# Output projection of a decoder block run inside the attention's engine programs

### Which function is being tuned?

```python
def _L0_attn_ref(x, wq, wk, wv, wo):
    b, s, _ = x.shape
    q = (x @ wq).reshape(b, s, N_HEADS, HEAD_DIM).transpose(0, 2, 1, 3)
    ...
    scores = jnp.einsum('bhqd,bhkd->bhqk', q, k) / HEAD_DIM ** 0.5
    causal = jnp.tril(jnp.ones((s, s), dtype=bool))
    scores = jnp.where(causal[None, None], scores, -jnp.inf)
    probs = jax.nn.softmax(scores, axis=-1)
    out = jnp.einsum('bhqk,bhkd->bhqd', probs, v)
    out = out.transpose(0, 2, 1, 3).reshape(b, s, DIM)
    return out @ wo
...
x = x + _L0_attn_ref(_layernorm(x, axis=-1), L0_attn_wq, L0_attn_wk, L0_attn_wv, L0_attn_wo)
x = x + _L0_xattn_ref(_layernorm(x, axis=-1), ctx_2048, ...)
x = x + _L0_ffn_ref(_layernorm(x, axis=-1), L0_ffn_Wg, L0_ffn_w1, L0_ffn_w2)
```

### Which lines change?

- The projection's instructions are appended to the attention's five programs; the stage of its own is gone, and with it one boundary.
- No new large buffers: the split weight lies in `at_qst`, the raw weight and x in `k`, the split row tiles in `at_qs`, the accumulators in the score banks `at_ring`.
- `wo` is loaded by 8 transfers in steps 29 to 32, its split and that of the first four row tiles are put at the end of step 33 on ScalarE and VectorE. The first x tiles are loaded in step 33, the others after the last step.
- ScalarE's and GpSimd's waits go by `attn_done` for each pair of tiles. GpSimd takes the inverse deviation once for four tiles instead of once for each, and the mean is no longer copied by GpSimd.
- At the attention's start five memsets move from GpSimd to VectorE, and GpSimd stacks q before k.

```diff
@@ -394,6 +395,19 @@
         m_loaded = [s.sem(f"at_m_loaded{i}") for i in range(4)]
         raw_moved = [s.sem(f"at_raw_moved{i}") for i in range(2)]
         passed_pool, passed_dve, passed_sp = (s.sem("at_passed_" + n) for n in ("pool", "dve", "sp"))
+        wo = [x[:].rearrange("p u h g c -> p (u h g c)").rearrange("p (k n) -> p k n", n=D) for x in qst]
+        left = t["k"][:].rearrange("p a c -> p (a c)").rearrange("p (k n) -> p k n", n=D)
+        wo_raw, x_in = left[:, 0:KD, :], [left[:, KD + c, :] for c in range(CH)]
+        ah, al = ([qs[i][:, c // 2, 2 * (c % 2):2 * (c % 2) + 2, :].rearrange("p h n -> p (h n)")
+                   .rearrange("p (k n) -> p k n", n=P) for c in range(CH)] for i in range(2))
+        y = ring
+        st6 = s.sb("op_st6", [P, CH, 6])
+        mv = s.sb("op_mv", [P, CH, 2])
+        ve = s.sb("op_ve", [P, NT])
+        op = {n: s.sem("op_" + n) for n in ("wo_loaded", "wo_hi", "wo_lo", "hi", "lo", "y_ready", "x1_done", "stats",
+                                            "moments", "eps", "kept", "rstd_ready", "passed_pool", "passed_dve")}
+        x_loaded = [s.sem(f"op_x_loaded{c}") for c in range(CH)]
+        rounds = NT // CH
         s.credit()
...
@@ -456,7 +470,24 @@
                         row = 64 * i + HD * u
                         sp.dma_start(t["act"][row:row + HD, bass.ds(TPB * b, TPB), :],
                                      x[32 * u:32 * u + HD, :, :]).then_inc(raw_moved[i], 16)
+                if isinstance(h, int) and HALVES - 3 <= h < HALVES + 1:
+                    sp.wait_ge(sm["k_stacked"], ONE + B)
+                    rows = io["wo"].rearrange("(a h d) c n -> c a d h n", h=REP, d=HD)[h - HALVES + 3]
+                    for a in range(2):
+                        g = 2 * (h - HALVES + 3) + a
+                        sp.dma_start(wo_raw[HD * g:HD * g + HD, :, :], rows[a]).then_inc(op["wo_loaded"], 16)
+                if isinstance(h, int) and h == HALVES + 1:
+                    load_x(0)
+
+            def load_x(j):
+                for c in range(CH):
+                    n = CH * j + c
+                    wait(sp, op["x1_done"], n - CH + 1)
+                    sp.dma_start(x_in[c], io["x_tiles"][n]).then_inc(x_loaded[c], 16)
+
             steps(sp, lambda: None, step)
+            with sp.Fori(1, rounds) as j:
+                load_x(j)
...
             def first():
-                for x in qst:
-                    pool.memset(f32(x[:, :, :, :, 48:64]), 0.0).then_inc(sm["filled"], 1)
-                pool.memset(f32(kst[:, :, :, 48:64]), 1.0).then_inc(sm["filled"], 1)
-                for x in vc:
-                    pool.memset(x[:], 1.0).then_inc(sm["filled"], 1)
-                pool.wait_ge(sm["filled"], ONE + 5)
+                stack_q(0, 0, 0)
                 stack_k(0)
-                for e in range(2):
-                    stack_q(e, e, 0)
+                stack_q(1, 1, 0)
...
+            with pool.Fori(0, rounds) as j:
+                wait_apart(pool, op["kept"], j + 1, op["passed_pool"])
+                now = ve[:, bass.ds(CH * j, CH)]
+                pool.tensor_tensor(now, t["mv1"][:, bass.ds(CH * j, CH), 1], t["eps"][:].to_broadcast([P, CH]),
+                                   ALU.add).then_inc(op["eps"], 1)
+                wait_apart(pool, op["eps"], j + 1, op["passed_pool"])
+                pool.tensor_tensor(t["rstd1"][:, bass.ds(CH * j, CH), 0], now, t["half"][:].to_broadcast([P, CH]),
+                                   ALU.pow).then_inc(op["rstd_ready"], 1)
...
+                    if p == 5 and isinstance(h, int) and h == HALVES + 1:
+                        first_splits()
                     if p % 2 == 0 and within(h + 1, 0, HALVES):
                         name = ("qa", "qb", "qd")[p // 2]
                         keep_q(h + 1, (2 * q + e + 1) % 4, name, bank(e, name), p // 2)
 
+            def split_hi(n, c):
+                act.wait_ge(sm["attn_done"], ONE + (CH // TPB) * (n // CH) + c // TPB + 1 if isinstance(n, int) else
+                            ONE + n // TPB + 1)
+                wait(act, op["y_ready"], n - CH + 1)
+                act.activation(ah[c].rearrange("p k n -> p (k n)"), t["act"][:, n, :], ACT.Copy).then_inc(op["hi"], 1)
+
+            def first_splits():
+                act.wait_ge(sm["q_turned"], ONE + 4 * HALVES)
+                act.wait_ge(op["wo_loaded"], ONE + 16 * G)
+                for k in range(KD):
+                    act.activation(wo[0][:, k, :], wo_raw[:, k, :], ACT.Copy).then_inc(op["wo_hi"], 1)
+                for c in range(CH):
+                    split_hi(c, c)
+
             steps(act, first, step)
+            with act.Fori(1, rounds) as j:
+                for c in range(CH):
+                    split_hi(CH * j + c, c)
...
+                for x in qst:
+                    dve.memset(f32(x[:, :, :, :, 48:64]), 0.0).then_inc(sm["filled"], 1)
+                dve.memset(f32(kst[:, :, :, 48:64]), 1.0).then_inc(sm["filled"], 1)
+                for x in vc:
+                    dve.memset(x[:], 1.0).then_inc(sm["filled"], 1)
...
+            def split_lo(n, c):
+                dve.wait_ge(op["hi"], ONE + n + 1)
+                dve.tensor_tensor(al[c].rearrange("p k n -> p (k n)"), t["act"][:, n, :],
+                                  f32(ah[c]).rearrange("p k n -> p (k n)"), ALU.subtract).then_inc(op["lo"], 1)
+
+            def project(j, ahead):
+                for c in range(CH):
+                    n = CH * j + c
+                    dve.wait_ge(x_loaded[c], ONE + 16 * j + 16)
+                    wait_apart(dve, op["y_ready"], n + 1, op["passed_dve"])
+                    dve.tensor_tensor(t["act"][:, n, :], y[c][:], x_in[c], ALU.add).then_inc(op["x1_done"], 1)
+                    if ahead:
+                        split_lo(n + CH, c)
+                    wait_apart(dve, op["x1_done"], n + 1, op["passed_dve"])
+                    dve.bn_stats(st6[:, c, :], t["act"][:, n, :]).then_inc(op["stats"], 1)
+                    wait_apart(dve, op["stats"], n + 1, op["passed_dve"])
+                    dve.bn_aggr(mv[:, c, :], st6[:, c, :]).then_inc(op["moments"], 1)
+                wait_apart(dve, op["moments"], CH * (j + 1), op["passed_dve"])
+                dve.tensor_copy(t["mv1"][:, bass.ds(CH * j, CH), :], mv[:]).then_inc(op["kept"], 1)
+
+            def first_splits():
+                for k in range(KD):
+                    dve.wait_ge(op["wo_hi"], ONE + k + 1)
+                    dve.tensor_tensor(wo[1][:, k, :], wo_raw[:, k, :], f32(wo[0][:, k, :]), ALU.subtract)\
+                        .then_inc(op["wo_lo"], 1)
+                for c in range(CH):
+                    split_lo(c, c)
 
             steps(dve, first, step)
+            project(0, True)
+            with dve.Fori(1, rounds - 1) as j:
+                project(j, True)
+            project(rounds - 1, False)
...
             def first():
+                pe.wait_ge(sm["filled"], ONE + 3)
...
-            steps(pe, first, step)
...
-def stage_out_proj(nc, io, t):
...
+            def project(j):
                 for c in range(CH):
                     n = CH * j + c
...
+                    pe.wait_ge(op["lo"], ONE + n + 1)
+                    wait(pe, op["x1_done"], n - CH + 1)
                     for k in range(KD):
                         m = split_passes(pe, y[c][:], (ah[c][:, k, :], al[c][:, k, :]),
                                          [w[:, k, :] for w in wo], k == 0, k == KD - 1)
-                    m.then_inc(sm["y_ready"], 1)
-
-            turns(pe, first, turn)
+                    m.then_inc(op["y_ready"], 1)
+
+            steps(pe, first, step)
+            pe.wait_ge(op["wo_lo"], ONE + KD)
+            pe.wait_ge(sm["m_kept"], ONE + HALVES)
+            project(0)
+            with pe.Fori(1, rounds) as j:
+                project(j)
...
-            stage_out_proj(nc, io, t)
```

More of the change, by code:

```diff
@@ L517, in step @@
                 if e == 1 and within(j, 0, B):
+                    if isinstance(j, int) and j == 0:
+                        pool.wait_ge(sm["filled"], ONE + 5)
                     wait_apart(pool, sm["sums"], 3 * (h - 3), passed_pool)
@@ L765, in load @@
+            def project(j):
                 for c in range(CH):
                     n = CH * j + c
[L767 to L851, removed]
-                for c in range(CH):
-                    n = CH * j + c
-                    pe.wait_ge(sm["lo"], ONE + n + 1)
-                    wait(pe, sm["x1_done"], n - CH + 1)
+                    pe.wait_ge(op["lo"], ONE + n + 1)
+                    wait(pe, op["x1_done"], n - CH + 1)
                     for k in range(KD):
@@ L1074, in norm_input @@
                     dve.tensor_scalar(xin[c][:, u, :], t["act"][:, TPB * n + u, :],
-                                      t["mean1"][:, TPB * n + u, :], t["rstd1"][:, TPB * n + u, :],
+                                      t["mv1"][:, TPB * n + u, 0:1], t["rstd1"][:, TPB * n + u, :],
```

(2 more changed lines are left out.)

### What did one profiled run look like?

The page is one execution under the profiler, slowest core; times in us unless marked ns, Lnnn a source line. Parts: engine busy times, 40 slices in busy tenths (PEclk is TensorE's granted clock), DMA queues, the critical chain, the costliest instruction groups (busy, mean ns, idle before and its releaser), DMA issues.

```text
span 3145.7 us, 46652 instructions
## 1 busy us (share of the span) xinstructions
PE 2806.4 (89%) x16538; PEld 2355.5 (75%) x16538; DVE 1324.7 (42%) x2260; ACT 886.9 (28%) x1637; POOL 867.1 (28%) x1208
## 2 busy tenths in 40 slices
PE   7979999948878770399999999999999999999998
PEld 6855555336666660399999999999999999999997
DVE  6756777436888884112313313213213223223211
ACT  2126666612445441112212212212112112112110
POOL 4546777513232225501201101201111110210210
PEclk9999999869998985699999999999999999999999
DMA  3102222222121213202303203203213212112110
GB/s 101 40 3 40 46 45 45 50 71 77 54 79 41 80 54 85 82 14 91 97 13 101 92 11 108 87 21 108 71 36 102 67 61 84 61 64 84 40 47 20
DMA packets 97028, 194.68 MB, mean 62 GB/s; under 512 B 22030, under 2 KB 23726, under 8 KB 96752
## 3 DMA queue, kind: packets, MB, share of 16 engines
q1 hardware_dynamic: 75072, 131.85, 14.4%
q0 software_dynamic: 21808, 60.65, 6.2%
HBM read 148.77 MB, written 38.94 MB: 60 GB/s over the span
## 4 chain that ended last, share of the span: by engine, by line
PE 58%; issue 2%; DMA 1%; DVE 0%; POOL 0%; ACT 0%; SPq 0%; DVEq 0%; POOLq 0%
PE ex_hid L1730 29%; PE ex_acc L102 9%; PE ex_acc L103 9%; PE ex_acc L104 9%; PE ex_xb L1700 1%; DMA ex_raw<-in_w_tiles_dram 1%; DVE ex_w_l L1632 0%; DVE ex_w_l L1635 0%; ACT ex_w_h L1601 0%; DMA ex_ys<-xn_dram,ex_rows_in 0%; POOL out_dram L1582 0%; DMA ex_ys<-slot_table_dram 0%; SPq L1528 0%; ACT ex_w_h L1603 0%; DVE ex_ys L1643 0%
## 5 line engine op out<-in xcount | busy, mean ns | idle before, releaser
L1651 DVE SCALAR_TENSOR_TENSOR ex_h0l<-ex_hid,ex_h0h 128x640 fp32r<-128x640 f32 x128 | 105.6, 825 | 689.9 <-ACT ex_h0h L1610 682.9
L1651 DVE SCALAR_TENSOR_TENSOR ex_h1l<-ex_hid,ex_h1h 128x640 fp32r<-128x640 f32 x128 | 105.6, 825 | 612.8 <-ACT ex_h1h L1610 578.5
L1610 ACT ACTIVATE ex_h0h<-ex_hid 128x640 fp32r<-128x640 f32 x128 | 90.3, 705 | 738.3 <-PE ex_hid L1730 725.9
L592 DVE TENSOR_REDUCE at_nb<-at_ring 128x2 f32<-128x512 f32 (+1 forms) x384 | 246.9, 686 | 121.8 <-PE at_ring L664 121.7
L1610 ACT ACTIVATE ex_h1h<-ex_hid 128x640 fp32r<-128x640 f32 x128 | 90.3, 705 | 736.7 <-PE ex_hid L1730 708.6
L1546 POOL COPY ex_gi<-ex_slot_gather 128x1 int32 (+1 forms) x84 | 16.2, 193 | 899.3 <-PE ex_xb L1700 890.6
L102 PE MATMUL ex_acc<-ex_w_h,ex_h1h 128*128 128x512 f32 x640 | 254.5, 398 | 0.0
L102 PE MATMUL ex_acc<-ex_w_h,ex_h0h 128*128 128x512 f32 x640 | 253.1, 395 | 0.0
L103 PE MATMUL ex_acc<-ex_w_l,ex_h0h 128*128 128x512 f32 x640 | 250.5, 391 | 0.0
L103 PE MATMUL ex_acc<-ex_w_l,ex_h1h 128*128 128x512 f32 x640 | 250.4, 391 | 0.0
L104 PE MATMUL ex_acc<-ex_w_h,ex_h1l 128*128 128x512 f32 x640 | 249.8, 390 | 0.0
(11 more groups left out here) (271 smaller groups left out, 5998.6 us busy)
## 6 DMA issues: line engine op xcount, KB each, us to landing
ex_raw<-in_w_tiles_dram SPq DMA_DIRECT2D x256, 256.0 KB
x_in<-in_x_dram SPq DMA_DIRECT2D x32, 256.0 KB
act<-at_raw SPq DMA_DIRECT2D x128, 64.0 KB
at_recb<-o_rec_dram SPq DMA_DIRECT2D x16, 512.0 KB
op_x<-in_x_dram SPq DMA_DIRECT2D x32, 256.0 KB
cx_ctx<-in_ctx_dram SPq DMA_DIRECT2D x16, 512.0 KB
out_dram<-cx_res SPq DMA_DIRECT2D x16, 512.0 KB
xn_dram<-cx_prob SPq DMA_DIRECT2D x16, 512.0 KB
```

The lines of the kernel that those rows point to most:

```text
L592: dve.tensor_reduce(nb[e][:, r, p % 2, heads, qb], bank(e, f"s{n}")[:].rearrange("p (h k) -> p h k", h=heads.stop - heads.start), AX.X, AL ...
L1610: act.activation(h[f % 2][0][:], hid[:, :, 0:HB], ACT.Relu).then_inc(sm["h_hi"], 1)
L1651: dve.scalar_tensor_tensor(h[f % 2][1][:], hid[:, :, 0:HB], 0.0, f32(h[f % 2][0][:]), ALU.max, ALU.subtract).then_inc(sm["h_lo"], 1)
```

### What were the times without the change?

| | before |
|---|---|
| time, median of 3 | 3150.95 us (3143.74 to 3153.2) |
| profiled execution: time / span | 3147.36 us / 3145.7 us |
| TensorE matmul busy over the span | 2806.4 us (89%) |
| VectorE / ScalarE / GpSimd busy | 42% / 28% / 28% |
| mean granted TensorE clock | 0.949 of full speed |
| last attention matmul to first projection matmul | 628.4 to 675.8 us of the span |
| projection's matmuls | 675.8 to about 768 us |

### Did it help?

Run time went down by 1.6%.

| | before | after |
|---|---|---|
| time, median | 3149.47 us (3143.74 to 3153.2, 4 runs) | 3098.78 us (3094.2 to 3100.0, 4 runs) |
| ratio after / before, 95% interval | | 0.9839 [0.9827, 0.9852] |
| profiled execution: time / span | 3147.36 / 3145.7 us | 3099.93 / 3098.2 us |
| TensorE matmul busy | 2806.4 us | 2804.7 us |
| last attention matmul ends | 628.4 us | 625.8 us |

The kernel is 50.7 us faster, between 46.6 and 54.5 us by the interval. TensorE does the same work (2806.4 and 2804.7 us busy); what went is mainly time in which it stood.

A forecast was written before the change was run, and what follows sets the result against it. It held that no engine bounds the kernel between attention and projection, and that TensorE bounds the projection behind that. Sum: 3151 - 46 - 3 + 1 = 3103 us, range 3094 to 3116.

The forecast's parts named there:

- The standing time goes, 46 us: Between attention and output projection: nearly all of TensorE's 47.4 us gap goes, its first projection matmul coming 46 us earlier.
- The chain that was forecast: At the seam: ScalarE's exponentials end at 625.8 us, eight copies follow, VectorE one behind; TensorE starts at about 630 us.
- The start of the attention gains 3 us: At the attention's start: GpSimd loses the memsets ahead of the first stacked q, which now precedes k; about 3 us.
- ScalarE's copies delay the last sums, and so the last reciprocal, by 2 to 3 us: At the attention's end: ScalarE's copies move the last reciprocal from 635.8 to about 638.5 us.
- TensorE, with four accumulators to fill, isn't stopped: In the projection's first round: four accumulators give TensorE some 12 us of work before VectorE can take the first.
- The first matmuls run at half clock as now: At the projection's start: the first matmuls run at half clock, as in the kernel before.
- The x tiles queued behind the last reciprocal's transfers cost 0 to 4 us: In the projection: the next x tiles, queued behind the last reciprocal's transfers, may cost 0 to 4 us.
- The rest of the projection stays as long as it is: Behind the seam: the remainder of the projection keeps its length, with no gain or loss.

### Why was the prediction right, and where its steps missed?

The forecast was 3103 us in a range of 3094 to 3116; the kernel took 3098.8.

**Main cause.** TensorE stood for 47.4 us between the attention's last matmul and the projection's first, and stands for 1.3 us after the change. Two parts of nearly the same size make this, and they lay one behind the other:

- The weight. Loading it early and nothing else, with the stage boundary left in place, cut the standing time from 47.4 to 24.7 us and the kernel's from 3149.9 to 3130.4 us.
- The drain of the last sums and the stage boundary, 23.4 us more (24.7 to 1.3). With the changed kernel's first row tiles made to wait for the drain, the weight still early and no boundary, the time went from 3098.8 to 3122.8 us. The boundary's own share was not measured; in the kernel before, 1.7 us lie between the end of the last multiplication and the first transfer of the weight.

With the weight loaded only after the last step the changed kernel took 3132.7 us. So neither part does it alone. The list of waits of the kernel before puts nearly all of it down to the weight (waiting engine, tile and line, what it waited for: us in total, times, longest):

```profile
ACT op_wo_hi L804 <- DMA op_wo_raw<-in_wo_dram: 42.7, 4, 28.0
```

ScalarE sat at the first of these instructions since its last copy of the attention, for 28.0 us; the drain and the boundary happened inside that wait.

**Step by step.**

1. *The standing time goes, 46 us.* Right: 47.38 less 1.33 is 46.05 us. The chain that was forecast is the one in the trace: last exponentials, the weight's four copies and the first tile's on ScalarE, the remainder of that tile on VectorE, the first matmul, 4.0 us from the end of the exponentials, about 4 as forecast.
2. *The start of the attention gains 3 us.* In the profiles the first transpose comes 3.0 us earlier behind the stage before it (178.93 to 184.28 us from the start of that stage's last instruction, against 178.37 to 186.76), and the last attention matmul ends 2.6 us earlier. In the total it is not shown: a kernel with this part and the smaller one on GpSimd alone took 0.9998 [0.9988, 1.0007] of the time before, which leaves room for none and for up to 3.8 us. In its trace 4.1 us gained at the attention's last matmul were 3.1 at the projection's first, 2.0 at its last and 0.6 at the cross-attention's first. From first transpose to last attention matmul the eight profiled kernels took 438.9 to 442.1 us, so a single profile shows a gain of this size at the first transpose better than behind it.
3. *ScalarE's copies delay the last sums, and so the last reciprocal, by 2 to 3 us, and TensorE, with four accumulators to fill, isn't stopped.* Wrong in the main cause and too small. The reciprocal came at 637.4 us, 4.2 after the 633.2 that the earlier end of the attention would have given, but the copy of the sums was only 1.3 us late. With the weight loaded and everything split after the steps, so that ScalarE has no such copies to make there, the last reciprocal still came 11.8 us after the last attention matmul; it was 11.6 in the changed kernel and 7.4 before. What the slow drains have in common lies in the transfers. In all three kernels that load the first x tiles in step 33, the 32 KB store of reciprocals issued behind them is followed by the load that needs it 4.0 to 4.2 us later; in the five others it is 1.9 to 2.0 us. That 512 KB load then starts 1.4 us ahead of the last stores instead of 4.1 to 4.4, and they are under way together; the last load of the denominators was issued 7.0 us after the first of the last stores instead of 4.3. The last reciprocal comes 11.6 to 12.4 us after the last attention matmul in these three kernels and 7.3 to 7.9 in the five others, one of which loads the weight early too. So the early x tiles are the likely cause, by comparison of the kernels; no run moved them alone. TensorE was stopped, for 0.97 us: at full clock its four accumulators were 11.2 us of work, not the forecast 12. The queue's transfers, first in the changed kernel and then in the kernel before:

```profile
620.92 2.01 SPq L486 DMA_DIRECT2D k<-in_x_dram  x4
...
623.12 0.33 SPq L446 DMA_DIRECT2D o_rec_dram<-at_rec  x1
...
627.14 0.66 SPq L462 DMA_DIRECT2D at_recb<-o_rec_dram  x1
```

```profile
623.68 0.44 SPq L432 DMA_DIRECT2D o_rec_dram<-at_rec  x1
...
625.61 0.66 SPq L448 DMA_DIRECT2D at_recb<-o_rec_dram  x1
...
629.76 2.45 SPq L457 DMA_DIRECT2D act<-at_raw  x4
```

4. *The first matmuls run at half clock as now.* Wrong. Before, TensorE had stood for 47 us, the granted clock was 0.50 (1.2 GHz), and 8 matmuls came every 0.43 us. After the change the granted clock rose to 1.00 between 625 and 626 us, while the attention's last products ran, and the 1.3 us of standing didn't lower it; the second matmul took 0.40 us and the next came 0.24 us later. Before, it had risen too, at 628 us, and was lost in the standing: it was 0.50 again from 632 us. The full clock gave 1.6 us (8 times 0.2). The Trainium skill, "TensorE: Matmul & The Clock Gate", section "What's actually happening", has it that the default is the throttled state and that activity releases it; both traces agree. The stretches around the rise, before and then after the change (stretch and length in us; busy time of TensorE, its weight loads, VectorE, ScalarE and GpSimd with their instructions; granted clock, share of the DMA engines, GB/s):

```profile
627.00:628.00 1.00, 1.00 (x8) 0.00 (x0) 0.00 (x0) 0.00 (x0) 0.00 (x0) 0.50 0.54 147
628.00:629.00 1.00, 0.40 (x4) 0.00 (x0) 0.00 (x0) 0.52 (x1) 0.00 (x0) 0.99 0.55 143
...
632.00:636.00 4.00, 0.00 (x0) 0.00 (x0) 0.22 (x1) 0.00 (x0) 2.34 (x1) 0.50 0.25 43
```

```profile
625.00:626.00 1.00, 0.80 (x8) 0.00 (x0) 1.00 (x3) 1.00 (x3) 0.00 (x0) 0.78 0.81 293
626.00:627.00 1.00, 0.00 (x0) 0.00 (x0) 1.00 (x3) 1.00 (x3) 0.00 (x0) 1.00 0.18 53
```

5. *The x tiles queued behind the last reciprocal's transfers cost 0 to 4 us (the sum's loss of 1 us has no other source).* They cost nothing that the trace shows: apart from the 0.97 us of point 3 TensorE doesn't stop between the projection's first matmul and its last.
6. *The rest of the projection stays as long as it is.* It got shorter by 3.0 us: from first to last matmul it took 91.4 us before and 88.4 after. 1.6 us is the clock of point 4, against it stands the stop of 0.97 us, and the rest is the pace: 0.234 us a matmul before and 0.227 after, about 2.5 us over 384 matmuls. The forecast had no term for the pace, and its cause is open.

**The sum.** Up to the cross-attention's first matmul the profiles give 2.6 + 46.05 + 3.0 us, less 0.65 us of a longer end of the projection (16.13 us from its last matmul to the next stage's first, 15.48 before): 51.0 us, which is 782.62 less 731.64. The forecast had 46 + 3 - 1 = 48. The 3 us between the two are the projection's 3.0 (points 4 and 6) and the 1 us for the x tiles that wasn't lost (point 5), less 0.4 at the start and 0.65 at the end. That the misses partly cancel is luck. Of this profile's 51.0 us the cross-attention gives back 3.2; the medians of all executions differ by 50.7. The forecast of 3103 us is 4.2 above the result, and 1.5 of that is its starting point, a median of 3151 us for the kernel before that came out at 3149.5 with one more execution.

**Where the give-back comes from.** Two sequences of the cross-attention take about 48.0 or about 51.0 us, in every kernel that was profiled; three kernels have one pair of about 49 as well. The stretches of the changed kernel from one such pair's end to the next's (columns as above) show the granted clock that goes with either, for the same 212 matmuls:

```profile
842.16:893.15 50.99, 40.38 (x212) 33.48 (x212) 43.03 (x86) 23.85 (x44) 14.34 (x13) 0.87 0.20 70
893.15:941.14 47.99, 37.82 (x212) 31.52 (x212) 42.61 (x87) 23.33 (x44) 13.97 (x12) 0.93 0.17 57
941.14:992.14 51.00, 40.40 (x212) 33.48 (x212) 43.06 (x86) 23.84 (x44) 14.33 (x13) 0.87 0.21 70
```

The profiled execution before had two of the long pairs and this one three; among the other kernels there are two or three as well, with parts of the change and without. From the cross-attention's first matmul to the next stage's first it took 409.2 us before and 412.4 after the change, and 413.1 in the kernel before with four weight buffers, which has nothing of the change. Why one pair is long and the next short is left open. A gain of 3 us elsewhere has to be seen against it.

### What carries over to other kernels?

When the tail of one stage feeds only the last tiles of the next, the next stage's first tiles can run under the tail; here that was worth about as much as the prefetch of the weight (23.4 and 22.7 us of standing). A wait's length in the profile is what was outstanding when the engine got there, not what removing its cause gives: count the links of the chain behind the last useful instruction and take away those that lie on it. Look at the DMA share before adding buffers: at 0.13 of the engines this load kept two of sixteen busy, and a second pair of buffers did nothing. A transfer that is issued early may slow the ones queued around it, as the x tiles probably did here: look at what else is in the queue at that time.

### What did the runs show of the hardware that was not expected?

- A weight load of 1 MB in 16 transfers whose source has an outer dimension of 2 went at 50 GB/s with 0.13 of the DMA engines busy, with two buffers or four. The x tiles, 256 KB each, landed in 2.7 us (median, in the changed kernel), which is 97 GB/s for each alone.
- The projection's 128x512 matmuls at full clock, with the same shapes and operand types, came every 0.234 us in every kernel with the projection's own buffers, and every 0.227 us in every kernel in which its operands lie in the attention's buffers; a TensorE weight load took 188 ns in both. Fewer GpSimd instructions, other PSUM banks and buffers moved by the size of the kept k, v and tables left it at 0.234. The cause is open.
- After a long stand the projection's first matmuls came at the spacing of half clock: 8 of them in the kernel before, 9 to 14 in the kernels of the experiments. A gain of 3 us ahead of such a place may be lost in it.
